# First attention leaves its output turned and undivided; the second projection divides it

## The chip, the cores and the metric

The kernel is one program on one NeuronCore of a Trainium2 chip. The engines run side by side and meet at semaphores: PE multiplies matrices (PEld is its weight load), DVE works on vectors, ACT evaluates functions and copies, POOL does general work and issues transfers, and SP issues transfers. The metric is the device time of one execution in microseconds (us), and times compared are medians of several runs.

## The reference

The input is x of 8 images, 32 x 32 places, 192 channels. Three residual blocks follow each other. Cut to what matters:

```python
# block 1: attention over the 1024 places of an image, 12 heads of 16 channels
qkv = gn(x).reshape(B, L, C) @ qkv_w + qkv_b
attn = einsum('bhqd,bhkd->bhqk', q * scale, k)
attn = softmax(attn + rel_h[..., :, None] + rel_w[..., None, :])
out = einsum('bhqk,bhkd->bhqd', attn, v)          # (B, heads, L, 16) -> (B, L, 192)
x = x + out @ proj_w + proj_b
# block 2: a second attention on ln(x), without the relative terms and without a projection after it
x = x + attention2(ln(x))
# block 3: each token goes through one of 16 small experts, picked by an argmax
x = x + experts(ln(x))
```

## The kernel before, in words

`hybrid_block` runs six parts one after the other, and a part's block ends when all engines and its awaited transfers are done: `project` with `first=True` (group norm, the queries, keys and values, relative terms), `attention` (block 1), `project` with `first=False` (the output projection of block 1, residual, layer norm, then queries, keys and values of block 2), `attention_pairs` (block 2), `route` and `experts`. The parts hand tensors on through DRAM. The change touches `attention` and the second `project`.

**`attention`** works in 24 steps (`STEPS`), each four heads (`GH`) of one image. A step has 16 blocks (`BLK`): two halves of 512 queries (`QH`) by eight tiles of 128 keys (`KT`). In a block PE makes the scores of two pairs of heads into `psS` (L373), ACT takes the exponential (L461), and PE multiplies the probabilities with the values into `psO` (L384), where each head has 32 rows: 16 of output and one of sums (the values carry a column of ones). So `psO` holds the output turned, channel by query, not yet divided.

The exponential needs the row maxima first. Four "max" jobs a block make scores for a later step into the ring `psR` of three banks (L355), and DVE reduces each (L507). A "rows" job in block 13 turns the maxima, and SP writes them as one more row of the queries (L268). A "back" job turns the output of a half back: ACT copies `psO` to `OT` (L452), PE transposes four pieces into a bank of the ring (L363), DVE takes the reciprocals of the sums (L524) and multiplies (L527) into `OS`, and SP stores 128 KB (L282). The back of half 0 stands in block 10 of its own step, that of half 1 in block 2 of the next. Jobs are numbered, and PE waits for `ring_free` before it fills a bank. The slots are counted anew in each body of two steps (`slot_of`, `slot_free`): a body has 134 jobs, not a multiple of three, so its first two jobs wait for one release more.

The queries also carry eight rows that depend on the key tile. In blocks 0 to 5 and 8 to 13 of a step, once the scores of that block are done, SP rewrites them (`rel_rows`, L276) for two blocks on, and PE waits for them (`relrow`). POOL loads the next step's operands, paced by `pvdone`: heads' queries and keys in blocks 5 to 7, relative rows in blocks 8 to 11 (L187 to L194), values in 12 and 13. All wait orders are written out by hand, each engine's program in order.

**`project`, second call**, has four rounds (`ROUNDS`) of two images, 2048 tokens, 16 tiles (`NT`). At first SP loads weights, and every engine waits for `wload`. In a round, POOL loads the attention's output (L1212, six transfers) and x (L1215) and adds the projection's bias to x (L1220). PE turns a tile of the attention (L1251), ACT copies it (L1365), PE projects it (L1258) into one of four banks, and DVE adds it to x (L1455). After each four tiles DVE takes mean and variance (L1458 to L1466), POOL the power (L1224), DVE normalises (L1471), PE turns it (L1267) and ACT copies it (L1370). Then PE makes queries and keys (L1290) and values (L1303). DVE adds the values' bias (L1503), then takes the low halves 1 and 2 (L1478; half 0 comes before the values), then begins the next round. SP stores x, the halves and the values.

## Time and profile before

| what | value |
|---|---|
| runs (median, lowest, highest) | 3075.79 us (3069.05 to 3080.05) |
| profiled execution, own time | 3074.15 us |
| its span, first to last instruction | 3072.5 us |
| mean granted TensorE clock | 0.927 |
| busy: PE, DVE, ACT, POOL | 88%, 76%, 63%, 29% of the span |
| first attention, steady steps | about 405 to 1407 us |
| second projection, to the first maxima of the second attention | about 1451 to 1727 us |

The busy shares are means over stages with different limits, so they don't say what a change in one stage is worth. The profiled execution stands for the others, since its time is near their median.

### The profile page before, as it was taken

What the parts mean: (1) busy time and instruction counts of PE and PEld (TensorE: products, weight loads), DVE (VectorE), ACT (ScalarE), POOL (GpSimd) and SP (SyncE); (2) the same over time, 40 slices, a digit from 0 to 9 for tenths busy, and PEclk for the clock granted to TensorE, in tenths of its full rate; (3) what the DMA queues carried; (4) which work ended last, traced back from release to release, by engine and by line L of the source; (5) the groups of instructions that cost most, each with busy time, mean ns of one, the idle gap of its engine ahead of it and who ended that gap; (6) DMA issues with size and microseconds to landing.
All of it is one profiled execution on the core that took longest, in us unless ns stands there. A gap on an engine that the chain in (4) does not pass through costs nothing. (4 is left out here: it accounts for less than half of the span.)

```text
span 3072.5 us, 57265 instructions
## 1 busy us (share of the span) xinstructions
PE 2701.5 (88%) x20914; PEld 1026.6 (33%) x20914; DVE 2335.8 (76%) x3728; ACT 1938.2 (63%) x3195; POOL 904.5 (29%) x1426
## 2 busy tenths in 40 slices
PE   5887899999999999997799699999999999981776
PEld 4665122222222222221565222222222222271655
DVE  4554899999989999993364699999999999671222
ACT  2443176767767766766344399999999999920332
POOL 0011333333333333321423111111111111046776
PEclk9777599999999999999799799999999999975999
DMA  5675545445445445533455331111111111160221
GB/s 117 200 225 176 98 97 108 96 95 109 97 91 110 95 93 107 102 79 62 123 169 153 86 89 44 44 42 44 42 42 42 42 42 44 48 151 4 62 63 44
DMA packets 174506, 274.82 MB, mean 89 GB/s; under 512 B 59596, under 2 KB 109462, under 8 KB 169650
## 3 DMA queue, kind: packets, MB, share of 16 engines
q0 software_dynamic: 63360, 155.78, 22.6%
q1 hardware_dynamic: 110900, 115.76, 13.5%
q8 instruction: 155, 2.54, 0.4%
q14 instruction: 91, 0.75, 0.1%
HBM read 174.45 MB, written 97.39 MB: 88 GB/s over the span
## 5 line engine op out<-in xcount | busy, mean ns | idle before, releaser
L461 ACT ACTIVATE a_probs<-a_psS 128x1024 f32<-128x1024 f32 x768 | 744.2, 1021 | 378.2 <-PE a_psS L373 378.2
L938 DVE TENSOR_REDUCE a_halfmax<-a_psR 128x2 f32<-128x1024 f32 x768 | 884.3, 1217 | 12.9 <-PE a_psR L764 12.7
L886 ACT ACTIVATE a_probs<-a_psS 128x512 f32<-128x512 f32 x1536 | 835.0, 596 | 84.1 <-PE a_psS L780 66.6
L507 DVE TENSOR_REDUCE a_halfmax<-a_psR 128x1 f32<-128x512 f32 x768 | 492.6, 685 | 40.3 <-PE a_psR L355 37.4
L507 DVE TENSOR_REDUCE h_halfmax<-a_psR 128x1 f32<-128x512 f32 x768 | 490.5, 685 | 26.5 <-PE a_psR L355 23.6
L801 PE MATMUL a_psO<-a_probs,a_v 128*17 128x256 f32 x6144 | 482.1, 386 | 21.6 <-ACT a_outT L868 20.3
L373 PE MATMUL a_psS<-a_qrows,a_krows 121*128 121x512 f16 x1536 | 401.6, 383 | 40.2 <-DMA a_qrows<-relh 39.1
L384 PE MATMUL a_psO<-a_probs,a_v 128*17 128x512 f32 x3072 | 405.9, 600 | 0.6 <-ACT a_probs L461 0.6
L801 PEld LDWEIGHTS a_psO<-a_probs,a_v 128*17 128x17 f32 x6144 | 103.3, 95 | 321.3 <-ACT a_probs L886 263.9
L1290 PE MATMUL p_psQ<-p_xnT,p_wqk 96*128 96x512 f32 x384 | 188.3, 655 | 16.0 <-DVE p_xnT L1444 13.9
L373 PEld LDWEIGHTS a_psS<-a_qrows,a_krows 121*128 121x128 f16 x1536 | 119.9, 98 | 228.7 <-DMA a_qrows<-relh 60.8
L355 PE MATMUL a_psR<-h_kmax,h_qmax 64*128 64x512 f16 x768 | 178.9, 405 | 19.7 <-POOL h_ident L40 19.3
L764 PE MATMUL a_psR<-h_krows,h_qrows 48*128 48x512 f16 x768 | 152.7, 394 | 24.1 <-DVE a_psO L930 13.2
L355 PE MATMUL a_psR<-a_kmax,a_qmax 64*128 64x512 f16 x768 | 163.9, 393 | 1.7 <-DVE a_halfmax L507 0.7
L780 PE MATMUL a_psS<-h_qrows,h_krows 49*128 49x512 f16 x768 | 151.1, 389 | 4.7 <-ACT a_probs L886 4.5
L780 PE MATMUL a_psS<-a_qrows,a_krows 49*128 49x512 f16 x768 | 149.9, 386 | 5.8 <-ACT a_probs L886 4.5
L1478 DVE SCALAR_TENSOR_TENSOR p_half<-p_qk,p_sc,p_half 128x2048 f16<-128x2048 f32 (+1 forms) x36 | 66.1, 1845 | 109.0 <-ACT p_half L1387 108.6
L764 PE MATMUL a_psR<-a_krows,a_qrows 48*128 48x512 f16 x768 | 146.7, 377 | 0.0
L2054 DVE TENSOR_SCALAR e_xm<-e_x 128x192 f32<-128x192 f32 x80 | 30.6, 383 | 146.2 <-DMA e_x<-x,e_slots 145.3
L666 POOL DMA_DIRECT2D a_v<-v x48 | 27.1, 565 | 387.1 <-PE a_psO L801 387.1
L1380 ACT ACTIVATE p_qk<-p_psQ,p_bqk 128x512 f32<-128x512 f32 x96 | 65.9, 686 | 117.1 <-PE p_psQ L1290 117.1
L355 PEld LDWEIGHTS a_psR<-h_kmax,h_qmax 64*128 64x128 f16 x768 | 41.0, 93 | 270.1 <-DVE h_halfmax L507 235.2
(213 smaller groups left out, 3177.2 us busy)
## 6 DMA issues: line engine op xcount, KB each, us to landing
qk<-p_half SPq DMA_DIRECT2D x96, 256.0 KB, 3.4
a_qrows<-rel POOLq DMA_DIRECT2D x96, 256.0 KB, 4.4
a_qrows<-qk POOLq DMA_DIRECT2D x144, 128.0 KB, 4.8
a_v<-v POOLq DMA_DIRECT2D x96, 136.0 KB, 2.4
relh<-p_rel SPq DMA_DIRECT2D x48, 256.0 KB
attn<-a_out SPq DMA_DIRECT2D x96, 128.0 KB, 2.4
v<-p_v SPq DMA_DIRECT2D x36, 272.0 KB, 3.4
rel<-p_rel SPq DMA_DIRECT2D x36, 256.0 KB
```

The source lines that it names most:

```text
L355: mm = nc.tensor.matmul(psR[:, slot, :], AM[b][half][at, p, P * qt:P * qt + P], KM[b][at, p, 512 * half:512 * half + 512], start=True, sto ...
L373: mm = nc.tensor.matmul(psS[:, (2 * n + j) % 4, :], K[buf][:, h, keys], A[buf][kt % NA][:, h, queries], start=True, stop=True)
L384: mm = nc.tensor.matmul(psO[VS * h:VS * h + VW, :], V[buf][:, kt, h, :], PT[:, blk % 2, h, :], start=(kt == 0), stop=(kt == KT - 1))
L461: nc.scalar.activation(PT[:, blk % 2, 2 * pair:2 * pair + 2, :], psS[:, b0:b0 + 2, :], ACT.Exp, scale=scale).then_inc(exped, 1)
L507: nc.vector.tensor_reduce(mx[:, unit, half:half + 1], psR[:, slot, :], AX.X, ALU.max)\
L764: mm = nc.tensor.matmul(psR[:, slot, 512 * r:512 * r + 512], A[b][of, pair, q:q + P], K[b][of, pair, 512 * kh:512 * kh + 512], start=True, ...
L780: nc.tensor.matmul(psS[:, bank(m + r), :], K[buf][of, pair, keys], A[buf][of, pair, queries], start=True, stop=True).then_inc(scores, 1)
L801: mm = nc.tensor.matmul(psO[VS * h:VS * h + VW, cols], V[buf][:, kt, h, :], PT[:, blk % 2, 2 * (h % 2) + h // 2, cols], start=(kt == 0 and ...
L886: nc.scalar.activation(PT[:, blk % 2, o, :], psS[:, bank(m), :], ACT.Exp, scale=scale)\
L938: nc.vector.tensor_reduce(MX[:, unit:unit + UNITS // QH // 2 + 1:UNITS // QH // 2, kh], psR[:, slot, :].rearrange("p (r k) -> p r k", r=2) ...
L1290: mm = nc.tensor.matmul(psQ[:, n % 2, :], WQK[:, c, P * m:P * m + P], XN[:, c, 512 * q:512 * q + 512], start=(c == 0), stop=(c == 1))
L1478: half = nc.vector.scalar_tensor_tensor(HL[1][:, m, tokens], QF[:, m, tokens], SC[:, m:m + 1], HL[0][:, m, tokens], ALU.mult, ALU.subtract)
```

## The change

The first attention no longer turns its output back. The "back" jobs, their waits and the special numbering of the ring go. ACT's copy `OT` is stored as it is, four transfers of 16 rows, into `attn1`, now channel by query. The four rows of sums are gathered by a transfer into a 128 x 16 tile `SU`, DVE takes the reciprocals in that shape (`invert`, after blocks 7 and 15), and SP stores them to a new tensor `recip1`. In the second projection SP (no longer POOL) loads both, `load_attn`, the reciprocals repeated for the 16 channels of a head. DVE multiplies the two (`normalise`, four passes of 512 tokens), and PE projects straight from the product: its transposes and ACT's copies of the attention go. For round 0, `load_attn(0)` stands ahead of the projection's weight and bias in SP's order; for the others it follows the stores of x of the round before, and the passes stand after the values and before the last low half.

```diff
                     after[blk] += [("max", j + i, offset) for i in range(PER_BLK)]
             if not (last and u == 1):
                 after[MAXBLK].insert(2, ("rows",))
-            after[KT + 2].append(("back", 0, 0))
-            if not (first and u == 0):
-                after[2].append(("back", -1, 1))
-            if last and u == 1:
-                after[BLK].append(("back", 0, 1))
             return after
...
-        def slot_free(n):
-            return n + 2 if n < 2 else n + 1
-        assert N_BODY % 3 == 2
-        SHIFT = (1 - (BASE1 - 1)) % 3
-        def first_slot(m):
-            return (m + SHIFT) % 3
...
-            def store(s, qh, base, n):
-                sp.wait_ge(ring_free, base + n + 4)
-                sp.dma_start(OD[s][:, 4 * qh:4 * qh + 4, :],
-                             OS[:, qh, :, :].rearrange("p (t h) d -> p t (h d)", t=4)).then_inc(stored[qh], 16)
-            for qh in range(QH):
-                nc.sync.sem_inc(stored[qh], 16)
+            def store(s, qh):
+                sp.wait_ge(otc, s * QH + qh + 2)
+                for h in range(GH):
+                    sp.dma_start(OD[s][HD * h:HD * h + HD, 512 * qh:512 * qh + 512], OT[VS * h:VS * h + HD, qh, :])\
+                      .then_inc(stored[qh], 16)
+                if s > 0:
+                    sp.wait_ge(recips[qh], s)
+                sp.dma_start(SU[:, qh, :], OT[HD:P:VS, qh, :]).then_inc(gathered[qh], 16)
+            def store_recips(s, qh):
+                sp.wait_ge(recips[qh], s + 1)
+                sp.dma_start(RD[GH * s:GH * s + GH, 512 * qh:512 * qh + 512], RC[:, qh, :]).then_inc(rstored[qh], 16)
...
                     if blk == 4 and not (first and u == 0):
-                        store(s - 1, 1, base, back_number(jobs, u, -1, 1))
+                        store(s - 1, 1)
+                    if blk == 2 and not (first and u == 0):
+                        store_recips(s - 1, 0)
+                    if blk == KT + 2 and not (first and u == 0):
+                        store_recips(s - 1, 1)
                     if blk == KT + 4:
-                        store(s, 0, base, back_number(jobs, u, 0, 0))
+                        store(s, 0)
                 if more:
                     row_of_maxima(1 - u, base + rows_number(jobs, u) + 4)
                 else:
-                    store(s, 1, base, back_number(jobs, u, 0, 1))
+                    store(s, 1)
+                    for qh in range(QH):
+                        store_recips(s, qh)
...
-            def job(jn, j, base, slot, free, buf, halves, rows):
-                pe.wait_ge(ring_free, base + free)
+            def job(jn, j, base, buf, rows):
+                slot = slot_of(base + jn)
+                pe.wait_ge(ring_free, base + jn + 1)
...
-                elif j[0] == "rows":
+                else:
                     pe.wait_ge(maxed, rows + 1)
                     mm = nc.tensor.transpose(psR[0:UNITS, slot, 0:P], MC[:, :], ident[:, :])
-                else:
-                    pe.wait_ge(otc, halves + QH * j[1] + j[2] + 2)
-                    for qt in range(4):
-                        mm = nc.tensor.transpose(psR[:, slot, P * qt:P * qt + P],
-                                                 OT[:, j[2], P * qt:P * qt + P], ident[:, :])
                 mm.then_inc(ring_full, 1)
...
-            def copy_out(s, qh, before):
+            def copy_out(s, qh):
                 act.wait_ge(pvdone, s * PVS + KT * (qh + 1) + 2)
-                if before is not None:
-                    act.wait_ge(ring_free, before + 4)
+                if s > 0:
+                    act.wait_ge(stored[qh], 64 * s)
+                    act.wait_ge(gathered[qh], 16 * s)
                 nc.scalar.copy(OT[:, qh, :], psO[:, :]).then_inc(otc, 1)
...
-                else:
-                    qh, half = j[2], steps * QH + j[1] * QH + j[2]
-                    o = psR[:, slot, :].rearrange("p (x v) -> p x v", v=VS)
-                    dve.wait_ge(ring_free, base + jn + 3)
-                    nc.vector.reciprocal(RC[:, :, :], o[:, :, HD:HD + 1]).then_inc(recips, 1)
-                    dve.wait_ge(recips, half + 1)
-                    dve.wait_ge(stored[qh], steps * 16 + (16 * j[1] + 16))
-                    nc.vector.tensor_tensor(OS[:, qh, :, :], o[:, :, 0:HD], RC[:, :, :].to_broadcast([P, 4 * GH, HD]),
-                                            ALU.mult).then_inc(ring_free, 1)
...
+            def invert(s, qh):
+                dve.wait_ge(gathered[qh], 16 * s + 16)
+                if s > 0:
+                    dve.wait_ge(rstored[qh], 16 * s)
+                nc.vector.reciprocal(RC[:, qh, :], SU[:, qh, :]).then_inc(recips[qh], 1)
+            def step(i, u, jobs, base):
+                s = 2 * i + u
+                for blk, js in enumerate(jobs[u]):
                     for jn, j in js:
-                        job(jn, j, base, slot(jn), u, 2 * i + u)
+                        job(jn, j, base, u, s)
+                    if blk == 7 and s > 0:
+                        invert(s - 1, 1)
+                    if blk == BLK - 1:
+                        invert(s, 0)
+                    if blk == BLK and s == STEPS - 1:
+                        invert(s, 1)
...
+            def load_attn(j):
+                rows = ON.rearrange("(b c p) t -> b p c t", b=B, c=2)
+                heads = RN.rearrange("(b c h o) t -> b c h o t", b=B, c=2, o=1)
+                for b in range(2):
+                    sp.dma_start(O[:, :, b * L:b * L + L], rows[bass.ds(2 * j + b, 1)].rearrange("b p c t -> (b p) c t"))\
+                      .then_inc(oload[b], 16)
+                    for c in range(2):
+                        sp.dma_start(RC[:, c, b * L:b * L + L], heads[bass.ds(2 * j + b, 1), c]
+                                     .rearrange("b h o t -> (b h) o t").to_broadcast([NH // 2, HD, L])).then_inc(oload[b], 16)
...
             else:
+                load_attn(0)
                 sp.dma_start(WP[:], W["proj_w"].rearrange("(c p) n -> p c n", p=CC)).then_inc(wload, 16)
                 sp.dma_start(BP[:, :], W["proj_b"].rearrange("(o n) -> o n", o=1).to_broadcast([P, C]))\
                   .then_inc(wload, 16)
...
                         sp.dma_start(dst, X[:, 4 * q:4 * q + 4, :]).then_inc(x2st, 16)
+                    if not last:
+                        load_attn(j + 1)
...
-                    for b in range(2):
-                        for g in range(NG):
-                            pool.dma_start(O[:, KT * b:KT * b + KT, GH * HD * g:GH * HD * g + GH * HD],
-                                           ON[j * (2 * NG) + (b * NG + g)])\
-                                .then_inc(oload, 16)
                     pool.dma_start(X[:, :, :], IN[bass.ds(j * PAIR, PAIR), :].rearrange("(t p) c -> p t c", p=P))\
                         .then_inc(xload, 16)
...
-            def turn_attn(i, j):
+            def proj(i, j):
                 if i == 0:
-                    pe.wait_ge(oload, j * 96 + 96)
-                    pe.wait_ge(qf, j * (4 * NCH) + 2)
                     pe.wait_ge(vt, j * (NT // 2) + 2)
-                pe.wait_ge(ots, j * NT + i + 1)
-                for c in range(2):
-                    mm = nc.tensor.transpose(psQ[0:CC, i % 2, P * c:P * c + P], O[:, i, CC * c:CC * c + CC], ident[:, :])
-                mm.then_inc(otp, 1)
-            def proj(i, j):
-                pe.wait_ge(ots, j * NT + i + 3)
+                if i % 4 == 0:
+                    pe.wait_ge(on, j * 4 + (i // 4 + 1))
                 pe.wait_ge(x2, j * NT + i + 1)
                 for c in range(2):
-                    mm = nc.tensor.matmul(PROJ[i % 4][:, 0:C], OTs[:, i % 2, c, :], WP[:, c, :], start=(c == 0), stop=(c == 1))
+                    mm = nc.tensor.matmul(PROJ[i % 4][:, 0:C], O[:, c, P * i:P * i + P], WP[:, c, :], start=(c == 0), stop=(c == 1))
                 mm.then_inc(pps, 1)
...
                     for i in range(NT + LAG):
                         if i < NT:
-                            turn_attn(i, j)
-                        if 1 <= i <= NT:
-                            proj(i - 1, j)
+                            proj(i, j)
                         if i >= LAG:
                             turn_x(i - LAG, j)
...
                     act.wait_ge(vt, j * (NT // 2) + 2)
-                    for i in range(NT + LAG):
-                        if i < NT:
-                            act.wait_ge(otp, j * NT + i + 1)
-                            if i >= 2:
-                                act.wait_ge(pps, j * NT + i - 1)
-                            nc.scalar.copy(OTs[:, i % 2, :, :], psQ[0:CC, i % 2, 0:2 * P].rearrange("p (c t) -> p c t", c=2))\
-                                .then_inc(ots, 1)
-                        if i >= LAG:
-                            t = i - LAG
-                            act.wait_ge(xtp, j * NT + t + 1)
-                            nc.scalar.copy(XN[:, :, P * t:P * t + P],
-                                           psR[0:CC, 2 + t % 2, 0:2 * P].rearrange("p (c t) -> p c t", c=2))\
-                                .then_inc(xnorm, 1)
+                    for t in range(NT):
+                        act.wait_ge(xtp, j * NT + t + 1)
+                        nc.scalar.copy(XN[:, :, P * t:P * t + P],
+                                       psR[0:CC, 2 + t % 2, 0:2 * P].rearrange("p (c t) -> p c t", c=2))\
+                            .then_inc(xnorm, 1)
...
+            def normalise(j, chunks):
+                for q in chunks:
+                    at = slice(512 * q, 512 * q + 512)
+                    dve.wait_ge(oload[q // 2], j * 48 + 48)
+                    nc.vector.tensor_tensor(O[:, :, at], O[:, :, at], RC[:, :, at], ALU.mult).then_inc(on, 1)
...
                     ins.then_inc(vt, 1)
+                if turned:
+                    normalise(j + 1, (0, 1))
                 if not first:
                     low_half(j, 1)
                 else:
                         a.then_inc(rlo, 1)
                 if ahead:
                     group_norm(j + 1)
+                if turned:
+                    normalise(j + 1, (2, 3))
                 if not first:
                     low_half(j, NCH - 1)
...
             dve.wait_ge(wload, NW)
+            if not first:
+                for q in range(4):
+                    normalise(0, (q,))
             with dve.Fori(0, ROUNDS - 1) as j:
                 round_of(j, False)
...
-    O1 = dram("attn1", (STEPS, P, KT, GH * HD))
+    O1 = dram("attn1", (STEPS, GH * HD, L))
+    R1 = dram("recip1", (STEPS * GH, L))
```

## Rows read from the trace of the kernel before

**Rows 1.** Windows by stage: stretch, its us, busy us (count) of each engine, PEclk, DMA share, GB/s.

```profile
405.00:1407.00 1002.00, 959.38 (x5825) 247.61 (x5825) 933.65 (x1537) 704.27 (x748) 348.03 (x667) 1.00 0.48 99
1451.00:1740.00 289.00, 229.40 (x984) 153.77 (x984) 132.07 (x361) 99.76 (x188) 87.92 (x85) 0.85 0.50 142
```

**Rows 2.** Waits, 500 to 1300 us: total us, times, longest.

```profile
PEld a_psS L373 <- DMA a_qrows<-relh: 38.7, 37, 2.7
```

**Rows 3.** Timeline of PE in the first attention: start, us, ... [idle before <- releaser].

```profile
777.82 1.04 PE L373 MATMUL a_psS<-a_qrows,a_krows 121*128 121x512 f16 x4
...
781.05 1.03 PE L373 MATMUL a_psS<-a_qrows,a_krows 121*128 121x512 f16 x4
...
796.62 1.04 PE L373 MATMUL a_psS<-a_qrows,a_krows 121*128 121x512 f16 x4
...
800.71 1.04 PE L373 MATMUL a_psS<-a_qrows,a_krows 121*128 121x512 f16 x4 [1.43 <-DMA a_qrows<-relh]
...
804.14 1.04 PE L373 MATMUL a_psS<-a_qrows,a_krows 121*128 121x512 f16 x4
...
817.73 1.04 PE L373 MATMUL a_psS<-a_qrows,a_krows 121*128 121x512 f16 x4
...
820.80 1.04 PE L373 MATMUL a_psS<-a_qrows,a_krows 121*128 121x512 f16 x4
```

**Rows 4.** Timeline of SP's transfers in the same step.

```profile
785.40 0.44 SPq L282 DMA_DIRECT2D attn<-a_out  x1
...
797.69 0.66 SPq L276 DMA_DIRECT2D a_qrows<-relh  x1
...
808.51 1.12 SPq L282 DMA_DIRECT2D attn<-a_out  x1
810.41 0.68 SPq L276 DMA_DIRECT2D a_qrows<-relh  x1
```

**Rows 5.** Timeline of PE's weight loads, at block 11 of that step.

```profile
804.13 0.55 PEld L373 LDWEIGHTS a_psS<-a_qrows,a_krows 121*128 121x128 f16 x4 [0.27 <-DMA a_qrows<-relh]
```

**Rows 6.** Groups of DVE's instructions by form: busy us, mean ns, idle before.

```profile
L524 DVE RECIPROCAL a_recip<-a_psR 128x16 f32<-128x16 f32 x48 | 12.4, 258 | 45.5 <-PE a_psR L363 40.9
...
L1785 DVE TENSOR_TENSOR f_x<-f_x,r_attn 128x1536 f32<-128x1536 f32 x4 | 6.9, 1758 | 0.0
```

**Rows 7.** Timeline at the start of the second projection, round 0.

```profile
1453.17 0.95 SPq L1133 DMA_DIRECT2D p_bv<-in_a_bv  x2
1454.17 0.43 SPq L1145 DMA_DIRECT2D p_wproj<-in_proj_w  x1
...
1460.63 5.31 POOL L1212 DMA_DIRECT2D p_attn<-attn  x6 [8.63 <-ACTq L1356]
1465.93 1.17 POOL L1215 DMA_DIRECT2D p_x<-in_x  x1
...
1475.22 6.66 POOL L1220 TENSOR_TENSOR p_x<-p_x,p_bproj 128x3072 f32<-128x3072 f32 x1 [8.12 <-DMA p_x<-in_x]
...
1482.02 0.62 DVE L1455 TENSOR_TENSOR p_x<-p_psV,p_x 128x192 f32<-128x192 f32 x2 [30.23 <-POOL p_x L1220]
...
1499.69 1.70 DVE L1471 TENSOR_SCALAR p_xm<-p_x,p_meanvar,p_rstd 128x192 f32<-128x192 f32 x5
```

**Rows 8.** Timeline of DVE across the boundary of rounds 1 and 2.

```profile
1597.59 0.62 DVE L1503 TENSOR_TENSOR p_v<-p_psV,p_bv 128x192 f32<-128x192 f32 x2 [0.68 <-PE p_psV L1303]
1598.13 4.61 DVE L1478 SCALAR_TENSOR_TENSOR p_half<-p_qk,p_sc,p_half 128x2048 f16<-128x2048 f32 x2
1602.65 0.61 DVE L1455 TENSOR_TENSOR p_x<-p_psV,p_x 128x192 f32<-128x192 f32 x2
...
1617.21 2.57 DVE L1471 TENSOR_SCALAR p_xm<-p_x,p_meanvar,p_rstd 128x192 f32<-128x192 f32 x8
```

**Rows 9.** DMA issues of the page: count, KB each, median us to landing.

```profile
attn<-a_out SPq DMA_DIRECT2D x96, 128.0 KB, 2.4
```

**Rows 10.** Windows: the beginning of round 0's residual, columns as in the first group.

```profile
1478.00:1487.00 9.00, 4.48 (x16) 4.24 (x17) 3.48 (x15) 0.97 (x3) 4.93 (x2) 0.62 0.13 44
```

More of the change, by code:

```diff
@@ L41, in make_identity, with attention @@
                             base=0, pattern=[[-1, P]], channel_multiplier=1).then_inc(done, 1)
-def attention(nc, name, rel, scale, QK, RL, RLH, VN, OD, onehot_dram, head, early=None):
+def attention(nc, name, rel, scale, QK, RL, RLH, VN, OD, onehot_dram, head, RD, early=None):
     QR = (3 if rel else 4) * HD
@@ L150, in slot_of @@
             return n % 3
-        def slot_free(n):
-            return n + 2 if n < 2 else n + 1
-        assert N_BODY % 3 == 2
-        SHIFT = (1 - (BASE1 - 1)) % 3
-        def first_slot(m):
-            return (m + SHIFT) % 3
-        def back_number(jobs, u, which, qh):
-            return next(n for js in jobs[u] for n, j in js if j[0] == "back" and j[1] == which and j[2] == qh)
         def rows_number(jobs, u):
@@ L386, in pv, with step @@
                 mm.then_inc(pvdone, 1)
-            def step(i, u, jobs, base, first, last, slot, free):
+            def step(i, u, jobs, base, first, last):
                 s = 2 * i + u
@@ L417, in step @@
                     pv(u, BLK - 1, blks, halves)
-                    for jn, j in jobs[u][BLK]:
-                        job(jn, j, base, slot(jn), free(jn), u, halves, s + 1)
             pe.wait_ge(const_done, 2)
@@ L970, in _, with project @@
                 step(ITERS - 1, u, JOBS_LAST, base_of(ITERS - 1), BASE1)
-def project(nc, name, first, IN, W, CONST, QK, VN, head, RL=None, RLH=None, ON=None, X2=None):
+def project(nc, name, first, IN, W, CONST, QK, VN, head, RL=None, RLH=None, ON=None, RN=None, X2=None):
     NT = PAIR // P
@@ L1073, in project @@
             made = sem("made")
-            oload = sem("oload")
+            oload = [sem(f"oload{b}") for b in range(2)]
+            on = sem("on")
             xb = sem("xb")
-            otp = sem("otp")
-            ots = sem("ots")
             pps = sem("pps")
@@ L1494, in round_of @@
                 dve.wait_ge(vst, j * 96 + 16)
+                turned = not first and not last
                 for n in range(NT // 2):
```

81 lines of the change are left out of this document (33 added, 48 removed).

## The prediction, on record before the change was run

> **What bounds the kernel now.** I read the windows by stage first, because the change touches two stages with different limits [rows 1]. In the first attention (405 to 1407 us) DVE is busy 933.65 of 1002 us and PE 959.38: both are nearly full. In the second projection with the gap after it (1451 to 1740 us) PE has 229.40 of 289 us and DVE 132.07: neither is full, so a chain sets the time there and each stage has to be read by itself.
>
> First attention: the PE timeline gives the pace of a step of 16 blocks [rows 3]. From 781.05 to 796.62 six blocks pass, 2.595 us each. Each block has four row maxima on DVE, so this is DVE's pace. What goes beyond 2.595 are four places in a step: block 2, where the output is turned back (777.82 to 781.05, 3.23 us, 0.63 over); block 10 (796.62 to 800.71, 4.09 us), which ends a wait for the `relh` rows; blocks 10 to 11, with the other turn (800.71 to 804.14, 3.43 us, 0.83 over); and the first block of every second step (817.73 to 820.80, 3.07 us, 0.47 over). The list of waits says how regular the row wait is: PEld waited 37 times for `relh` between 500 and 1300 us, 38.7 us in all [rows 2], about two waits in each of the 17.7 steps of 45 us. One is the stall before block 10, and the other is before block 11: its rows were issued at 797.69 [rows 4] and the weight load that they release starts at 804.13 after 0.27 us of idleness [rows 5]. They take 6.4 us. This matters more than the turn: the turn in block 10 is done in the shadow of this wait.
>
> Second projection: the DVE timeline at a round's boundary [rows 8]. DVE empties the last values at 1597.59, does two low halves from 1598.13, and begins the residual at 1602.65 at once. The residual and norm then run without a gap worth naming to 1619.78 (17.13 us), and only then can PE finish turning x and begin the queries. So DVE's own order is the chain from the values to the end of the norm. PE and ACT, which turn the attention here, hang on DVE's additions.
>
> **First attention, part by part.** *Turn in block 2*: four transposes, a reciprocal and a multiplication go. 0.63 us in each of 23 steps: -14.5 us. *Turn in block 10*: also 0.83 us, but block 11 waits for rows issued at block 9, and nothing in the change moves those or the POOL loads that fill the queues then. I take 0. Bounds: 0 and -19 (0.83 x 23). *Ring seam*: before, a body of 134 jobs ends off the ring of three, and the first two jobs of a body wait for one more release; now slots run on. 0.47 us in 11 bodies: -5.2. *Reciprocal*: `invert` stays on DVE, twice a step, 128x16 from SBUF. The row of the old one is 258 ns from PSUM [rows 6]; bounds 0 and 0.26 us. As DVE sets the pace I take 0.18, nearer the upper: 46 x 0.18 = +8.3. *Its waits*: the gather is issued in block 4 (or 12) and used after block 7 (or 15), three blocks or 7.8 us later. The five SP issues take 2.2 us at 0.44 each [rows 4], and a store of 128 KB lands in 2.4 [rows 9], so I cost the wait at nothing; if it weren't covered, the maxima of the next block would queue behind it on DVE. *SP*: one store of 0.44 or 1.12 us becomes four stores and a gather, and one more transfer for the reciprocals follows in block 10 or 2. Behind the five in SP's order stand the rows of blocks 7 and 15. At 785.40 five issues of 0.44 end 2.2 us later, inside a block of 2.6 us. I take 0; what it costs otherwise is a rival. *ACT's copy* waits for stores a step old: 0. *End of the stage*: copy, stores, gather, reciprocal and its store stand one behind the other, two landings of 2.4 us where there was one, less the transposes; two turns go from the last step, too. Together +2 (0 to +4).
>
> Sum: -14.5 - 5.2 + 8.3 + 2 = -9.4 us.
>
> **Second projection, part by part.** PE loses 32 transposes a round and ACT 16 copies: worth 0, since DVE is the chain. *Normalising passes*: four per round on DVE, 96 x 1024 f32 each, two after the values and two before the last low half, that is between 1598.13 and 1602.65, where nothing hides them. A product of the same kind is 1758 ns for 1536 elements [rows 6], 1.14 ns each, so 1.17 us for 1024: 4 x 1.17 = 4.7 us at each of three boundaries, +14.0 (12.8 to 15). The four of round 0 are covered by the load of x. *Clock*: PE can do only four tiles before DVE's first addition, so it now idles about 5 us at each boundary. Round 0 shows what such a start costs: DVE waits for x until 1482.02, and its chain ends at 1501.39, 19.4 us, not 17.1 [rows 7, 8]; the granted clock around its start was 0.62 [rows 10], so part of it at the lower level of 1.2 GHz. The difference is 2.2 us, part of it from turns that are gone. I take 2 for each of three rounds: +6 (0 to +7).
>
> *Round 0*: x is loaded by POOL after `xnorm`, which ACT raises when all weights are in. Before, POOL was released at 1460.63, spent 5.31 us on the six attention loads and issued x at 1465.93; x with its bias followed to 1481.88 and DVE began at 1482.02 [rows 7]. Now POOL saves the 5.31 us, but the projection's weight and bias are queued on SP behind six new loads of 3,072 KB. The same amount (attention and x) took from 1460.63 to 1475.22 before, 14.6 us. From the old issue of the projection's weight at 1454.17 that gives 1468.8, and weight and bias some 3 us later (half of their old way to 1460.63): x would be issued at about 1472, 6 us later than now. +6. Bounds: -2 (the six issues cost 0.5 us each, like the two at 1453.17, and the weights land as now, so 1463.6 for 1465.93) and +32 (1,536 KB of reciprocals, each row read 16 times, moving as slowly as the three broadcast bias loads, 288 KB from 1453.17 to 1460.63 at the latest, 40 us, so 1494.2 + 3). I stay with the total amount, as its shape is nearest.
>
> A rule bears on this term. The Trainium skill, "DMA: Bandwidth & Descriptors", section "Rules for kernel authors", says that a small outermost dimension confines a whole transfer to that many engines; the broadcast loads have six head rows outermost. By its figure of 27 GiB/s for one engine, 352 KB on each of the first six would be an estimate of 12 us, and the term +4; no trace here shows on how many engines such a load runs.
>
> Sum: 14.0 + 6 + 6 = +26 us.
>
> **Forecast.** The profiled execution took 3074.15 us (span 3072.5), 1.64 us below the median of the three runs, 3075.79. 3074.15 - 9.4 + 26 = 3090.8; I say 3091. The kernel gets slower by 0.5%: the turn saves in the first attention half of what it seems to, and its division comes back on DVE at the one place of the second projection where DVE has nothing to hide it.
>
> **Rivals.** *Only the passes cost* (chance 0.20): the clock and round 0 cost nothing, since POOL's saved 5.31 us pay for the later weights. Then -9.4 + 14 = +4.6, 3079. For it: POOL's row; against: the wait for all weights.
> *SP comes late with the rows* (0.13): if each of the five takes the 1.12 us of the store at 808.51, they end at 814.1, and the rows of block 15, now issued at 810.41 and wanted at 817.73 - 2.60 = 815.13, come 3.7 us later than now against a slack of 4.7 - 2.4 = 2.3: +1.4 a step, +32, 3123; with half the steps 3107. Against: each of the new stores is a quarter as large.
> *Slow broadcast* (0.04): the +32 of round 0 for +6, 3117.
> *Rows come early* (0.08, the faster side): if output stores of fewer, longer pieces relieved the queues, the rows of blocks 10 and 11 would land within a block. Then the stall of 1.5 us and the second turn of 0.83 go too, 23 x 2.33 = -54, giving 3037. It decides from 1.15 us a step on, where it outweighs the +17 of the sum and 9 more. Against: no store is in flight at block 8 to 10; POOL's loads are.
> My forecast has 0.55 (3084 to 3104).
>
> The range reaches from below the passes-only case to the middle of late rows and slow broadcast: 3074 to 3112. Outside are the early rows (0.08) and half of the upper cases (0.09). About 0.3%, 9 us, is what a measurement here can tell from no change. Slower by more: 0.55 + 0.13 + 0.04 = 0.72; same 0.20; faster 0.08.
>
> **What would show it.** Right: block 2 at 2.6 us; blocks 10 to 11 still ended by `relh`, 3 us or more; no 3.07 us at any seam; four products of 1.1 to 1.2 us on DVE between the values and the residual, which begins 9 us after them; x issued after 1468. Wrong: low halves or passes in DVE's gaps, the row waits gone or moved to blocks 7 and 15, a reciprocal waiting for its gather.

## The result, and the profile after

The changed kernel takes 3087.90 us (median of 7 runs, 3083.99 to 3096.10); the kernel before took 3075.79 beside it (3069.05 to 3080.40). The ratio is 1.0050 with a 95% interval of 1.0036 to 1.0064: slower by half a per cent. The forecast was 3091, range 3074 to 3112.

Four marks cut both profiled executions into stages: the first scores of the first attention, the first transfer of the second projection, the first maxima of the second attention, the end.

| us | before | after | difference | forecast |
|---|---|---|---|---|
| start to first scores | 361.2 | 358.1 | -3.1 | 0 |
| first attention | 1090.1 | 1074.2 | -16.0 | -9.4 |
| second projection | 276.3 | 305.1 | +28.8 | +26 |
| the rest | 1344.9 | 1345.0 | +0.2 | 0 |
| span | 3072.5 | 3082.3 | +9.8 | +16.6 |

The first attention has the same code in five of the runs below and took 1073.1 to 1077.4 us there; the second projection is unchanged in five others and took 308.4 to 311.3. So the same code differs by 4 to 6 us a stage from one profile to another, and 305.1 is a short one. With the means (1075.9 and 308.9, the changed kernel's own included) the balance is -14 and +33. Its sum is more than the 12.1 us between the medians, so the shares of the two stages are known to some 5 us only. The profiled executions lie below the medians of their kernels, 3083.99 against 3087.90 after and 3074.15 against 3075.79 before.

**First attention.** Windows of single blocks of one step of the changed kernel, each from one block's first scores to the next (columns as in [rows 1]); blocks 0 to 3, 7 to 11, 13 and 15. A block is counted here from its own scores, so what the prediction calls block 10 (796.62 to 800.71) is block 9.

```profile
764.50:767.09 2.59, 2.59 (x18) 0.63 (x16) 2.57 (x6) 1.95 (x3) 0.00 (x0) 1.00 0.00 1
767.09:769.69 2.60, 2.60 (x18) 0.63 (x16) 2.59 (x5) 2.41 (x3) 2.04 (x4) 1.00 0.21 63
769.69:772.29 2.60, 2.60 (x18) 0.64 (x17) 2.58 (x5) 1.94 (x2) 0.00 (x0) 1.00 0.22 67
772.29:774.88 2.59, 2.59 (x18) 0.63 (x16) 2.57 (x5) 1.94 (x2) 2.18 (x4) 1.00 0.29 74
...
782.67:785.27 2.60, 2.60 (x18) 0.63 (x17) 2.58 (x5) 1.94 (x2) 1.52 (x3) 1.00 0.93 118
785.27:787.87 2.60, 2.60 (x18) 0.64 (x17) 2.58 (x6) 1.95 (x3) 1.52 (x3) 1.00 1.11 123
787.87:792.11 4.24, 2.67 (x19) 0.64 (x17) 3.96 (x7) 2.40 (x3) 2.06 (x4) 1.00 1.05 133
792.11:795.34 3.23, 2.66 (x16) 0.63 (x17) 1.82 (x3) 1.94 (x2) 0.27 (x1) 1.00 0.72 149
795.34:797.93 2.59, 2.59 (x16) 0.63 (x16) 1.95 (x4) 1.94 (x2) 0.22 (x1) 1.00 0.47 119
...
800.53:803.73 3.20, 3.20 (x19) 0.82 (x18) 3.15 (x8) 1.94 (x2) 0.77 (x2) 1.00 0.36 99
...
806.32:808.92 2.60, 2.60 (x18) 0.64 (x16) 2.58 (x5) 1.94 (x2) 0.00 (x0) 1.00 0.00 0
```

Block 2 is at 2.60 us and no seam is left (the first block of a step is 2.59), against 3.23 and 3.07 in [rows 3]. Blocks 9 and 10 still take 4.24 and 3.23. Block 13, with the "rows" job, takes 3.19 us in both kernels (medians); it is a fifth place that the prediction left out of its list, and the change doesn't touch it. In the quiet blocks the first busy number, PE's, equals the whole window, while DVE's is 0.01 to 0.03 us short of it: PE shows no gap there, which speaks for PE as the pace; the forecast had named DVE. The difference is small and the ends of matmuls are modelled, so e4 below is the test. The last columns show the transfer engines: nearly saturated in blocks 7 to 9 (0.93 to 1.11), idle in block 15.

**Second projection.** The start of round 0 in the timeline of the changed kernel (SP, DVE, POOL), from the stage's first transfer:

```profile
1432.21 0.34 SPq L1119 DMA_DIRECT2D p_wqk<-in_a_wqk  x1
...
1435.06 0.43 SPq L1110 DMA_DIRECT2D p_attnT<-attn  x1
1435.54 1.67 SPq L1113 DMA_DIRECT2D p_recipT<-recip  x2
...
1439.45 1.31 SPq L1136 DMA_DIRECT2D p_wproj<-in_proj_w  x1
...
1461.00 4.63 DVE L1448 TENSOR_TENSOR p_attnT<-p_attnT,p_recipT 96x1024 f32<-96x1024 f32 x4 [28.33 <-DMA p_bproj<-in_proj_b]
1461.75 1.19 POOL L1203 DMA_DIRECT2D p_x<-in_x  x1 [28.86 <-ACTq L1333]
1470.14 6.65 POOL L1208 TENSOR_TENSOR p_x<-p_x,p_bproj 128x3072 f32<-128x3072 f32 x1 [7.21 <-DMA p_x<-in_x]
1476.92 0.62 DVE L1424 TENSOR_TENSOR p_x<-p_psV,p_x 128x192 f32<-128x192 f32 x2 [11.29 <-POOL p_x L1208]
```

DVE's wait of 28.33 us ends with the projection's bias, the last weight; x is issued 29.5 us after the stage's start, against 14.6 in [rows 7], and the residual begins after 44.7 against 30.7. In the windows of that wait the transfer engines first move 183 GB/s, then 111 with a third of them busy:

```profile
1440.00:1450.00 10.00, 0.00 (x0) 0.00 (x0) 0.00 (x0) 0.00 (x0) 0.00 (x0) 0.50 0.88 183
1450.00:1455.00 5.00, 0.00 (x0) 0.00 (x0) 0.00 (x0) 0.00 (x0) 0.00 (x0) 0.50 0.38 111
1455.00:1461.00 6.00, 0.00 (x0) 0.00 (x0) 0.00 (x0) 0.00 (x0) 0.00 (x0) 0.50 0.30 111
```

The boundary of rounds 0 and 1, DVE's timeline and then PE's; it answers to [rows 8]:

```profile
1529.24 0.62 DVE L1480 TENSOR_TENSOR p_v<-p_psV,p_bv 128x192 f32<-128x192 f32 x2 [0.68 <-PE p_psV L1281]
1529.78 2.34 DVE L1448 TENSOR_TENSOR p_attnT<-p_attnT,p_recipT 96x1024 f32<-96x1024 f32 x2
1532.05 2.34 DVE L1454 SCALAR_TENSOR_TENSOR p_half<-p_qk,p_sc,p_half 128x2048 f16<-128x2048 f32 x1
1534.31 2.35 DVE L1448 TENSOR_TENSOR p_attnT<-p_attnT,p_recipT 96x1024 f32<-96x1024 f32 x2
1536.58 2.34 DVE L1454 SCALAR_TENSOR_TENSOR p_half<-p_qk,p_sc,p_half 128x2048 f16<-128x2048 f32 x1
1538.85 0.61 DVE L1424 TENSOR_TENSOR p_x<-p_psV,p_x 128x192 f32<-128x192 f32 x2
...
1555.15 2.57 DVE L1440 TENSOR_SCALAR p_xm<-p_x,p_meanvar,p_rstd 128x192 f32<-128x192 f32 x8
```

```profile
1539.25 2.93 PE L1238 MATMUL p_psV<-p_wproj,p_attnT 96*128 96x192 f32 x8 [5.26 <-DVE p_x L1424]
1541.97 2.65 PE L1238 MATMUL p_psR<-p_wproj,p_attnT 96*128 96x192 f32 x8
1544.45 1.47 PE L1238 MATMUL p_psV<-p_wproj,p_attnT 96*128 96x192 f32 x8
```

The four passes stand between the last values and the residual, which begins 9.1 us after them. PE has idled 5.26 us by then, and the same eight products take 2.93 us, then 1.47: 1.2 GHz first (granted 0.50 from 1538.85 to 1544.40), then 2.4 (1.00). The chain of residual and norm is 18.87 us long, 17.13 before.

### The profile page after: what moved, and what is told of

It reads as the page before. It is cut to its first block and busy times, and to the rows that moved or that the text cites. A ratio compares the mean times of both kernels' runs of the same rounds, so it can differ in the third digit from the quotient of the medians.

```text
span 3082.3 us, 56550 instructions
## 1 busy us (share of the span) xinstructions
PE 2663.4 (86%) x20594; PEld 1001.0 (32%) x20594; DVE 2330.1 (76%) x3696; ACT 1913.9 (62%) x3131; POOL 883.0 (29%) x1402
## 5 line engine op out<-in xcount | busy, mean ns | idle before, releaser
L355 PE MATMUL a_psR<-h_kmax,h_qmax 64*128 64x512 f16 x768 | 179.0, 405 | 16.7 <-POOL h_ident L40 16.4
```

Of the source, the lines that this page charges most:

```text
L355: mm = nc.tensor.matmul(psR[:, slot, :], AM[b][half][at, p, P * qt:P * qt + P], KM[b][at, p, 512 * half:512 * half + 512], start=True, sto ...
```

## The experiments

"First attention" and "second projection" are lengths between the marks above; ratios are to the kernel before, on the same chip. Each length is from one profiled execution, each ratio from medians. The edits below are shortened; `...` stands for what is left out.

| run | first attention | second projection | ratio, 95% interval |
|---|---|---|---|
| changed kernel | 1074.2 | 305.1 | 1.0050 (1.0036 to 1.0064) |
| e1 | 1073.1 | 299.8 | 1.0039 (1.0027 to 1.0052) |
| e2 | 1077.3 | 301.7 | 1.0017 (1.0005 to 1.0028) |
| e3 | 1077.4 | 308.6 | 1.0056 (1.0040 to 1.0072) |
| e4 | 1078.8 | 311.3 | 1.0076 (1.0060 to 1.0091) |
| e5 | 1077.1 | 309.8 | 1.0068 (1.0050 to 1.0085) |
| e6 | 1093.6 | 309.7 | 1.0114 (1.0098 to 1.0131) |
| e7 | 1104.9 | 309.1 | 1.0136 (1.0120 to 1.0153) |
| e8 | 1076.7 | 292.2 | 1.0012 (1.0002 to 1.0022) |
| e9 | 1070.6 | 308.4 | 1.0014 (1.0004 to 1.0024) |
| e10 | 1076.8 | 279.1 | 0.9979 (0.9969 to 0.9989) |
| e11 | 1063.0 | 285.6 | 0.9938 (0.9921 to 0.9954) |
| e12 | 1097.8 | 275.4 | 1.0037 (1.0018 to 1.0057) |

In the profiles of the changed kernel, e1, e2, e9, e10 and e12 the queries of one of the four rounds took 19.9 us, not 21.8 to 23; it was round 0 in the changed kernel and a later one in the others. So their second projections are 2 to 3 us shorter by chance.

**e1, weights first.**

```diff
-                load_attn(0)
                 sp.dma_start(WP[:], ...)
                 sp.dma_start(BP[:, :], ...)
+                load_attn(0)
```

> The changed kernel with the projection's weight and bias ahead of load_attn(0) in SP's order; nothing else. Quantities: from the stage's first transfer to the first residual addition (changed kernel 44.7 us, before 30.7), and the total (3087.9). Theory, queue: the weights are late because six loads stand ahead of them; then x is issued some 10 us after the start, but its 1,536 KB share the engines with the 3,072 KB of load_attn(0), so the residual begins after 31 to 39 us and the total falls by 6 to 13, to 3075 to 3082. Rival: the bias's transfer is slow by itself (its issue took 3.72 us), then 44 to 45 us and 3086 to 3090. The clock may give back up to 4 us in round 0's queries under either.

Measured: x issued 10.9 us after the start, first residual after 37.6 (44.7). The theory's place in the queue is right and the bias is not slow by itself. But x lands only 18 us after its issue, beside the 3,072 KB, and DVE's last passes wait for the repeated reciprocals:

```profile
1467.06 2.38 DVE L1448 TENSOR_TENSOR p_attnT<-p_attnT,p_recipT 96x1024 f32<-96x1024 f32 x2 [9.05 <-DMA p_recipT<-recip]
```

Round 0's queries took 21.8 us for 19.9. The total falls by 0.1%, less than expected.

**e2, reciprocals from plain rows.**

```diff
-    sp.dma_start(RC[:, c, ...], heads[2j + b, c]...to_broadcast([NH // 2, HD, L]))
+    sp.dma_start(RC[:, c, ...], rows[2j + b, :, c, :]...)
```

> The changed kernel with RC loaded from 96 plain rows of the attention's output instead of six rows repeated 16 times: the same 1,536 KB and the same four issues. The division is wrong by this (the product is of other numbers), the work is the same. Theory, shape: from 1450 to 1461 us only 0.30 to 0.38 of the transfer engines were busy, 6 of 16 being 0.375, so the repeated loads run on few engines at their end and hold up the weights behind them; with plain rows that end of 11 us goes and the residual begins 34 to 37 us after the start (44.7), the total 3077 to 3081. Rival, amount: 3,072 KB ahead of the weights cost what they cost; 43 to 46 us, total 3085 to 3090.

Measured: the weights are in after 21.4 us (28.8), the residual begins after 37.7. The windows of that wait:

```profile
1442.00:1452.00 10.00, 0.00 (x0) 0.00 (x0) 0.00 (x0) 0.00 (x0) 0.00 (x0) 0.50 1.03 253
1452.00:1455.50 3.50, 0.00 (x0) 0.00 (x0) 0.08 (x1) 0.00 (x0) 0.00 (x0) 0.50 0.58 140
```

The same bytes now move at 253 GB/s on all engines, and the long end is gone: 7 of the 14 us are the shape of the repeated load, a bit less than the 8 to 11 expected. The Trainium skill ("DMA: Bandwidth & Descriptors", "Rules for kernel authors") says that an outermost dimension under 16 confines a transfer to at most that many engines. The loads have six rows outermost, and the trace agrees: the share after 1450 is 0.38 and 0.30, six of 16 being 0.375, and its packets of 4,096 bytes are in flight six at a time from 1449.5 to 1458.5 us, 16 at a time before that and in e2. So the long end comes from the few engines, and not from slower reading of repeated rows: a packet took 0.16 us (median) while six were in flight, and 0.26 in e2.

**e3, all passes early; e8, two early and two between the values.**

```diff
+                normalise(j + 1, (0, 1))        # e3: (0, 1, 2, 3)
                 low_half(j, 0)
...
                     ins.then_inc(vt, 1)
+                    if n in (2, 5):             # e8 only
+                        normalise(j + 1, (2 + (n == 5),))
-                normalise(j + 1, (0, 1))
-                normalise(j + 1, (2, 3))
```

> The changed kernel with the four normalising passes of the next round moved ahead of the low half 0, where DVE stands idle for 19 to 21 us; round 0 as it is. Theory, passes on the path: the time from the last value addition to the next residual falls from 9.33 to 4.8 us at three boundaries, -13.6 us, and with a shorter idle time of PE ahead of the projection part of the 1.6 us that each residual chain is longer than before (18.7 to 18.9 against 17.1) comes back too: total 3069 to 3075. First rival: the loads of the next round land only when the low half is due (x lands there now), so that each round's values come 4.5 us later and the total stays at 3084 to 3088. Second rival: only the passes come back and the clock's 1.6 us a round stay: 3074.

> The changed kernel with the next round's passes for the first image ahead of the low half 0 and those for the second behind the third and sixth pair of value additions, one each. In the run with all four early the loads of the second image landed 24 us after their issue, at 1521.6 us, and the values waited. Theory, passes and idle time on the path: from the last value to the next residual 4.8 us (9.33), the chain of residual and norm 16.8 us (18.7 to 18.9) as in that run, the values stage at most 1 us longer each; so 5.5 to 6.5 us at each of three boundaries, the second projection 286 to 292 us (305 to 311), ratio to the kernel before 0.999 to 1.001. Rival: a pass between the values holds PE's two banks and costs its 1.17 us each time, then 3 us a boundary come back and the ratio is 1.002.

Measured: in both, the time from the last value to the residual is 4.79 us at each boundary. In e3 that gain is lost again, since the loads for the second image come late; DVE's timeline:

```profile
1510.39 2.36 DVE L1448 TENSOR_TENSOR p_attnT<-p_attnT,p_recipT 96x1024 f32<-96x1024 f32 x2 [12.98 <-DMA p_recipT<-recip]
1521.57 4.80 DVE L1448 TENSOR_TENSOR p_attnT<-p_attnT,p_recipT 96x1024 f32<-96x1024 f32 x2 [8.82 <-DMA p_recipT<-recip]
1526.29 2.34 DVE L1454 SCALAR_TENSOR_TENSOR p_half<-p_qk,p_sc,p_half 128x2048 f16<-128x2048 f32 x1
```

The low half waits for them and the values come about 1 us later and take 12 us for 9: the first rival of e3. In e8 the second image's passes stand where their loads are long in. The passes between values cost nothing visible in rounds 1 and 2 (values stage 9.09 and 9.08 us, 9.04 and 9.05 in the changed kernel) and 1.3 us in round 0 (10.7 for 9.4). PE now idles 1.70 us, not 5.26, and its first products run at the full clock:

```profile
1544.14 1.57 PE L1238 MATMUL p_psV<-p_wproj,p_attnT 96*128 96x192 f32 x8 [1.70 <-DVE p_x L1424]
1545.54 1.46 PE L1238 MATMUL p_psR<-p_wproj,p_attnT 96*128 96x192 f32 x8
```

The chain is 16.84 us long in round 1. Against the mean of the unedited second projections, 308.9 us, e8 saves 16.7: 3 x 4.54 of the passes, and the rest from the three chains (16.84, 17.83 and 16.72 us for 18.87, 18.76 and 18.69), less what round 0's values take back. Its ratio, 1.0012, lies just outside the 0.999 to 1.001 expected.

**e4, three reciprocals for one.**

```diff
+                for x in range(2):
...
+                    nc.vector.reciprocal(RX[:, x, qh, :], SU[:, qh, :])...
                 nc.vector.reciprocal(RC[:, qh, :], SU[:, qh, :])
```

> The changed kernel with three reciprocals for each one of the first attention (two more of 128x16 into a scratch tile, twice a step). Theory, PE sets the pace (in the quiet blocks PE runs from one instruction into the next, and the ring of three lets DVE fall behind by a block's part and catch up at the row waits): the total stays within 3 us of 3087.9 and blocks 7 to 8 and 15 to 0 stay at 2.60 us. Rival, the prediction's term, DVE sets the pace: 0.16 to 0.18 us for each of 94 more, 15 to 17 us, 3103 to 3105.

Measured: blocks 8 and 0, behind the reciprocals, take 2.69 us, all others what they took; 0.09 in each of 47 places is 4.2 us for 94 more. One reciprocal costs nothing: in the changed kernel blocks 8 and 0 take 2.60 us like the others, and in the windows above DVE is busy for 2.58 us in block 8, with the reciprocal's 0.24 us (six instructions), as in block 7 without it (five). The records of successive maxima on DVE overlap, at 783.39 us by 0.09, so a stage that looks nearly full had slack; three reciprocals are more than it. The total rose by more than the theory's 3 us, by 0.26%; the first attention has 3 us of that, and a long second projection and rest, which the edit doesn't touch, have the remainder. DVE's pace is ruled out, as it asked for 15 to 17 in the first attention.

**e5 and e6, one turn put back.** The old "back" job with its DVE work, into a scratch tile: e5 in block 10, e6 in block 2.

```diff
+            after[KT + 2].append(("turn", 0, 0))                          # e5
+            if not (first and u == 0): after[2].append(("turn", -1, 1))   # e6
```

> The changed kernel with the old turn of half 0 put back in block 10 (four transposes into the ring, a reciprocal and a product on DVE into a scratch tile that nothing reads; 24 times). Theory, hidden by the row wait: block 10 to 11 is ended by relh either way, 3.3 us in the changed kernel and 3.3 to 3.45 with the turn, so first to last scores of the first attention stay at 1063 to 1067 us (1063.8) and the ratio to the kernel before at 1.004 to 1.007. Rival, each turn costs its PE time: 0.63 us in each of 24 steps, 15 us more, 1079 us, ratio 1.010.

> The changed kernel with the old turn of half 1 put back in block 2 (same work, 23 times). Theory, PE sets the pace and nothing hides it there: 0.63 us a step in blocks 2 to 4, 14.5 us; first to last scores 1077 to 1081 us (1063.8 without), ratio to the kernel before 1.009 to 1.011. Rival, a late row or the wait at block 10 takes it up: under 5 us more, ratio 1.004 to 1.007.

Measured: e5 leaves the first attention at 1077.1 us (1073.1 to 1077.4 without), e6 makes it 1093.6, 17.7 over the mean of 1075.9. One window of block 10 in e5:

```profile
791.35:794.57 3.22, 3.15 (x20) 1.06 (x21) 1.81 (x3) 1.94 (x2) 0.26 (x1) 1.00 0.75 155
```

and PE's timeline of block 2 in e6, with the turn ahead of block 3's scores:

```profile
776.36 1.04 PE L388 MATMUL a_psS<-a_qrows,a_krows 121*128 121x512 f16 x4
...
779.10 0.66 PE L378 MATMUL a_psR<-h_ident,a_outT 128*128 128x128 f32 x4
779.59 1.03 PE L388 MATMUL a_psS<-a_qrows,a_krows 121*128 121x512 f16 x4
```

In block 10 PE is busy 3.15 us for 2.66, and the block is as long as without (3.22 and 3.23): the turn fills the wait. In block 2 the same turn makes the block 0.63 us longer, 3.23 for 2.60, in 22 of the 24 steps, as in the kernel before. Both theories hold. The 17.7 us of e6 are 3 more than 23 such turns; its blocks 9 and 10 are longer too (means 4.41 and 3.45 for 4.27 and 3.33); why stays open.

**e7, SP's stores two blocks later.**

```diff
-                    if blk == 4 and not (first and u == 0):
+                    if blk == 6 and not (first and u == 0):
                         store(s - 1, 1)
-                    if blk == KT + 4:
+                    if blk == KT + 6:
                         store(s, 0)
...
```

> The changed kernel with the four stores and the gather moved from SP's blocks 4 and 12 to blocks 6 and 14, behind the rows of blocks 7 and 15, and everything that follows from the gather two blocks later. Theory, SP late in some steps: the rows of blocks 7 and 15 are issued 1.07 us after the scores again (1.80 and 2.37 in the changed kernel), the means of blocks 6 to 7 and 14 to 15 go from 2.67 and 2.66 us to 2.60, 2 to 4 us of the whole; the longer end of the stage may cost up to 1 us. Rival: those means come from transfers of POOL that collide, and stay at 2.66. In the total it is within the scatter (ratio 1.003 to 1.006).

Measured: the rows of blocks 7 and 15 are on time again (means 2.60 and 2.60), as expected. But block 9, with the wait at its end, grew from 4.24 to 5.74 us (medians), and the first attention by 29 us. Block 10's row is issued 1.07 us after block 8's scores as before, but 128 KB now stand in front of it, in already full queues. Neither theory had this.

**e9, POOL's relative rows later.**

```diff
-                    elif blk in (8, 9, 10, 11):
-                        load_rel(s, buf, blk % 2, (blk - 8) // 2)
-                if blk in (12, 13): load_values(s, buf, blk - 12)
+                    elif blk in (8, 9): load_values(s, buf, blk - 8)
+                    elif blk in (10, 11, 12, 13):
+                        load_rel(s, buf, blk % 2, (blk - 10) // 2)
...
```

> The changed kernel with POOL's loads of a step in another order: values in blocks 8 and 9, the four loads of relative rows in blocks 10 to 13 (before: relative rows in 8 to 11, values in 12 and 13). In the changed kernel the transfer engines are busy 0.93 to 1.11 of the time in blocks 7 to 9 of a step and 0.36 to 0.00 in blocks 13 to 15. Theory, the rows of blocks 10 and 11 are late for the queue of POOL's loads (as the run with 128 KB of stores in block 6 showed, where block 10 came 1.3 us later a step): with 184 KB less in front of each, the waits of 1.64 and 0.73 us at blocks 10 and 11 shrink to under 1 us together and first to last scores fall from 1063 to 1067 us by 23 to 50 us, ratio to the kernel before 0.988 to 0.998. Rival: the wait only moves, to the rows of blocks 12 to 15 or to the loads at the start of the next step; less than 10 us of difference, ratio 1.002 to 1.008.

Measured: block 10 falls from 3.35 to 2.60 us (medians), but block 9 stays at 4.21, and blocks 10, 12 and 14 are late now and then (means 2.89, 2.67, 2.86). The profiled first attention is 5 us under the mean, which would be the rival's size, but that execution was the slowest of its twelve (3089.86 us, median 3080.18). The ratio falls by 0.36%, 11 us, and e11, with the same first attention, has 1063.0, 13 us under the mean. So the gain lies between the rival's and the 23 to 50 us of the theory. Block 11's row was held up by the relative rows, and block 10's, by exclusion, by the nine loads of queries and keys before them; e12 moves those, and the wait moves with them.

**e10, e11, e12, together.** e10 is e1 with e8. e11 adds e9 and raises `xnorm` ahead of ACT's wait for the weights. e12 moves POOL's nine loads to blocks 4 to 6 and SP's first count for x ahead of its loads.

> Both edits of the second projection together: weight and bias ahead of load_attn(0), and the passes split as in the run e8. Theory, the two losses add up: first residual 37 to 38 us after the stage's start (44), 4.8 us from last value to next residual, second projection 284 to 289 us (305 to 311 changed, 276 before); ratio to the kernel before 0.997 to 1.000, which is the first attention's gain of some 16 us less what is left of round 0. Rival: the clock at the start of round 0 takes back what the earlier start gives (as the run with the weights first alone: 3 us longer queries): 290 to 292 us, ratio 1.000 to 1.002.

> All of e9 and e10, and x of round 0 no longer held back until the weights are in (the starting count of xnorm is raised ahead of ACT's wait for the weights). Theory: x is issued within 2 us of the stage's start and the first residual begins 25 to 32 us after it, second projection 276 to 283 us; with the rows' gain of e9 the ratio to the kernel before is 0.982 to 0.992. If e9 gives nothing, 0.994 to 0.998.

> As e11, with two mends that its trace asks for. POOL's nine loads of queries and keys stand in blocks 4 to 6 (5 to 7), the values in 7 and 8, the last loads for the maxima in 9 and not 4, the relative rows in 10 to 13. And SP raises the count that POOL's first load of x waits for ahead of its own loads, not behind them (in e11 x was still issued 8.7 us after the stage's start, and the first residual stood at 36.5). Theory, queue: the transfer engines are saturated in blocks 6 to 8 and free when the row of block 10 is issued, so block 9 to 10 falls from 4.2 to under 3.2 us and first to last scores from 1052.6 to 1020 to 1035; x at the start gives a first residual at 22 to 30 us. Ratio to the kernel before 0.978 to 0.988. Rival: the saturation hits the row of block 7, issued in block 5 behind SP's stores, instead: block 6 to 7 rises by what 9 to 10 loses, and the ratio is 0.988 to 0.994, with only x's part gained.

Measured: e10 does better than expected, 279.1 us (2 to 3 of them by the queries of one round), with a ratio of 0.9979. e11 is the shortest, 0.9938 (0.9921 to 0.9954), with a first attention of 1063.0; its x was not early (issued 9.3 us after the stage's start, since POOL also waits for a count that SP raises behind its loads), and the first residual stayed at 36.5. In e12 x is issued after 1.5 us, yet the residual begins after 33.6, not 22 to 30: the repeated reciprocals come last. In its first attention the rival's mechanism came true, as the wait moved to block 7's row, but at a higher price: the ratio, 1.0037, lies above both ranges. Windows of blocks 6 to 8:

```profile
783.73:788.93 5.20, 2.67 (x18) 0.63 (x16) 3.95 (x7) 1.94 (x2) 3.03 (x6) 1.00 1.09 123
788.93:792.43 3.50, 3.50 (x16) 0.64 (x16) 1.29 (x2) 1.94 (x2) 0.00 (x0) 0.72 0.89 103
792.43:795.72 3.29, 3.29 (x18) 0.76 (x17) 2.65 (x5) 2.12 (x3) 0.56 (x1) 0.78 0.21 51
```

A wait of 2.5 us costs more than itself here: in the next two blocks PE runs without a gap, but at a granted clock of 0.72 and 0.78, so that they take 3.50 and 3.29 us. This happened in 14 of the 22 steps with such a wait.

## Why the prediction was right, and where its steps were off

The direction and the size of the total were right, and so was the account by stages: the first attention gains less than it seems to, and the second projection loses more. But two terms were wrong, in opposite directions, by about 8 us each. That they cancel in the total is luck.

- *Turn in block 2, -14.5; ring seam, -5.2.* Right. Measured from the median and mean spacings: 0.62 us in 23 steps and 0.22 a step, -14.3 and -5. e6 puts the first back and loses 17.7.
- *Turn in block 10, 0.* Right, for the reason given; e5 shows it.
- *Reciprocals, +8.3.* Wrong, and with it "this is DVE's pace": the pace of 2.595 is PE's. The step that failed took four maxima for the limit because DVE was near full, without looking for its slack in one block. The blocks behind a reciprocal take 2.60 us like the others, and in e4 two more cost 0.09 us together.
- *SP's five issues, 0.* Nearly: rows of blocks 7 and 15 are issued 1.80 and 2.37 us after the scores, 1.07 before. That makes one step's block 6 4.17 us long and four blocks 14 2.7 to 3.2; some 4 us with the last step's. The rival of late rows exists, at about an eighth of its 32 us. Blocks 10 and 11 became 0.17 us shorter a step (-4), so that these sizes add up to -16.5 for the -16.0 measured.
- *End of the stage, +2.* From the last copy to the next stage 7.05 us, 4.34 before: +2.7.
- *Passes, +14.* 3 x 4.54 = 13.6, and e8 gives all of it back.
- *Clock, +6.* The three chains grew by 1.6 to 1.7 us each, 5.0. With PE's idle time shortened, in e3 and e8, the chain is back at 16.7 to 17.8 us in five of six boundaries and stays at 18.96 in the sixth: the idle time is the main cause, not the only one.
- *Round 0, +6.* Wrong by 8: counted from the stage's start, x is issued 14.9 us later and the residual begins 14.0 us later, not 6. The step that failed took the rate of the plain loads of before for the repeated ones, and the nearest row for the shape, the slow bias loads, was set aside as a rival. With plain rows (e2) x is issued 7.6 us later, near the 6. e2 puts 7.4 us of the weights' delay on the shape; e1 shows that their place behind the loads is the condition for it. In the one profile of the changed kernel 4.3 us came back in round 0, whose queries ran at the full clock (19.9 us for 23.1); the five other runs with the same second projection have 22.1 to 22.9 us there, so that was luck of this execution.

What stays open: how the 3.1 us before the first attention arise. With one profile of the kernel before they can't be told from scatter (356.7 to 360.5 us in the thirteen profiles of the changed code).

## What to carry to other kernels

An engine that is busy 93% of a stage need not be its pace: look at one quiet period, and the engine without a gap in it is the one whose work counts. Work taken from inside a wait saves nothing, and work moved to a boundary where a chain runs costs its full length, and more where it leaves PE idle; in this kernel the same four passes cost almost nothing where DVE waited anyway, two ahead of the first low half and two between the value additions (e8). A load that repeats rows is to be costed by its shape, and nothing that many engines wait for belongs behind it in a queue.

## What the runs showed of the hardware

- In blocks 7 to 9, while POOL's nine loads of 128 KB onto 16 partitions each and then the relative rows are under way, the transfer engines are at 0.93 to 1.11 and move only 118 to 133 GB/s; plain rows over 96 partitions (e2) reach 253 at 1.03. No run changes the number of partitions alone, so that it is the cause is not shown. 128 KB of stores more in front (e7) make the wait for a 32 KB row 1.5 us longer. The Trainium skill ("SBUF — State Buffer", "Door 1: The DMA port swizzle") lets a transfer's rate depend on the ports that its partitions reach, four partitions to a port in a row of 16, at 27.2 GB/s each: an estimate of 109 GB/s for 16 partitions, near the windows' 118 to 133, in which other transfers run too.
- In the second projection a low half on DVE, with two large tiles from SBUF, and POOL's addition exclude each other. The timeline of e8's round 0:

```profile
1519.47 6.69 POOL L1208 TENSOR_TENSOR p_x<-p_x,p_bproj 128x3072 f32<-128x3072 f32 x1 [15.76 <-DMA p_x<-in_x]
1520.60 7.71 DVE L1454 SCALAR_TENSOR_TENSOR p_half<-p_qk,p_sc,p_half 128x2048 f16<-128x2048 f32 x1 [5.97 <-ACT p_half L1356]
```

  The low half, 2.34 us alone, ends 2.15 us after POOL's addition has ended. In round 0 of the changed kernel DVE began 0.11 us ahead of POOL, and POOL's addition took 8.81 us for 6.69. The Trainium skill ("SBUF — State Buffer", "SBUF: two separate sides") calls the port pair that both use an exclusive lock, held for the whole instruction by the one that starts first; the trace agrees.
- PE's granted clock can fall within the first attention after a single wait. In e12 PE stood for 2.1 to 4.2 us once in each of 22 steps. Behind 14 of these waits the clock was at 0.50 for 3.4 us (twice 6.8), the lower level of 1.2 GHz; behind the other eight, of 2.2 to 2.5 us, it stayed at 1.00. In the changed kernel it fell behind two of 22 waits, of 1.96 and 2.09 us, and stayed at 1.00 behind the others, 1.4 to 2.3 us long. So in this kernel the length of a wait doesn't tell by itself what the clock does after it.
